# Every second low part of the experts' weights made by Pool in two operations

### What does this kernel compute?

```python
# LSTM over t (128 steps), n = 32 rows, D = H = 128
a = x_t @ Wx + b + prev_h @ Wh
c = sigmoid(f) * c + sigmoid(i) * tanh(g);  h = sigmoid(o) * tanh(c)
# FFN on the 32*128 vectors h: RMS norm, one shared expert, 2 of 8 routed experts
normed = h * rsqrt(mean(h**2) + 1e-8) * norm_weight
shared = relu(normed @ sw1 + sb1) @ sw2 + sb2               # 128 -> 512 -> 128
scores, idx = top_k(sigmoid(normed @ router_w.T), 2);  comb = scores / (sum + 1e-6)
routed = sum over e of comb[e] * (relu(normed @ ew1[e] + eb1[e]) @ ew2[e] + eb2[e])
out = x + shared + routed
```

### Which lines change?

The low parts of splits 5, 7, ..., 19 (eight of 128 x 512) are no longer made by DVE in one `scalar_tensor_tensor`. In the same step Pool multiplies the raw weights by the scale into a new f32 buffer `w_scaled`, and subtracts the high part from it. In Pool's program this stands behind the operations on the rms and ahead of the scatters of that step. The first routed unit waits for both engines' low parts.

```diff
+def by_pool(i):
+    return i >= 4 and i % 2 == 1
+def lows_done(n, pool=False):
+    return sum(len(SPLITS[i][2]) for i in range(n) if by_pool(i) == pool)
...
+        w_scaled = sb("w_scaled", [128, E // 2, 128])
...
@@ Pool, step s
+                i = s - SPLIT_AT - 1
+                if 0 <= i < len(SPLITS) and by_pool(i):
+                    layer, part, (k,) = SPLITS[i]
+                    before_it = lows_done(i, pool=True)
+                    by, into = ((w1_col, w1), (w2_unit, w2))[layer]
+                    pool.wait_ge(s_scales, SCALES)
+                    wait(pool, s_pool_lo, before_it)
+                    nc.gpsimd.tensor_tensor(w_scaled[:, :, :], raw(layer, part, k), by[:, 0:1].unsqueeze(2).broadcast_to([128, E // 2, 128]),
+                                            ALU.mult).then_inc(s_scaled, 1)
+                    pool.wait_ge(s_scaled, before_it + 1)
+                    pool.wait_ge(s_split_hi, splits_done(i + 1))
+                    nc.gpsimd.tensor_tensor(into[1][k][:, part, :], w_scaled[:, :, :], into[0][k][:, part, :],
+                                            ALU.subtract).then_inc(s_pool_lo, 1)
...
@@ DVE, step s
-                if SPLIT_AT < s <= SPLIT_AT + len(SPLITS):
+                if SPLIT_AT < s <= SPLIT_AT + len(SPLITS) and not by_pool(s - SPLIT_AT - 1):
...
@@ TensorE, layer 1
-                    pe.wait_ge(s_split_lo, splits_done(2))
+                    pe.wait_ge(s_split_lo, lows_done(2))
...
-                    pe.wait_ge(s_split_lo, splits_done(len(SPLITS)))
+                    pe.wait_ge(s_split_lo, lows_done(len(SPLITS)))
+                    pe.wait_ge(s_pool_lo, lows_done(len(SPLITS), pool=True))
```

More of the change, by code:

```diff
@@ L385, in adaln_ffn_kernel @@
         s_split_hi, s_split_lo = sem("weight_hi_done"), sem("weight_lo_done")
+        s_scaled, s_pool_lo = sem("weight_scaled"), sem("weight_lo_by_pool")
         s_bias = sem("gate_bias_step")
@@ L1113, in layer2 @@
                 if u == 0:
-                    pe.wait_ge(s_split_lo, splits_done(4))
+                    pe.wait_ge(s_split_lo, lows_done(4))
                     pe.wait_ge(s_part[1], PART_STEPS)
```

### What does the profiler show before the change?

The page is one execution under the profiler, slowest core; times in us unless marked ns, Lnnn a source line. Parts: engine busy times, 40 slices in busy tenths (PEclk is TensorE's granted clock), DMA queues, the critical chain, the costliest instruction groups (busy, mean ns, idle before and its releaser), DMA issues.

```text
span 442.2 us, 14647 instructions
## 1 busy us (share of the span) xinstructions
PE 366.5 (83%) x5523; PEld 321.8 (73%) x5523; DVE 321.5 (73%) x1283; ACT 216.3 (49%) x628; POOL 148.0 (33%) x238
## 2 busy tenths in 40 slices
PE   3766765777767798999998799999987998999991
PEld 2545554556655687999987689988976988999991
DVE  6588777897887488777689887688788644654483
ACT  2243435745766455666653456654645442444430
POOL 5010010012663002720573066274003736700561
PEclk9999999995955699999999999999999998999996
DMA  5572480091104012552443233334313525644221
GB/s 157 187 208 87 135 202 2 15 285 36 38 34 110 2 26 64 113 94 67 90 80 80 55 103 98 75 83 102 84 44 62 150 66 105 145 102 73 62 73 54
DMA packets 79901, 40.36 MB, mean 91 GB/s; under 512 B 36915, under 2 KB 76503, under 8 KB 79834
## 3 DMA queue, kind: packets, MB, share of 16 engines
q1 hardware_dynamic: 75706, 31.04, 29.5%
q0 software_dynamic: 3840, 7.87, 6.4%
q10 hardware_dynamic: 288, 0.52, 0.4%
HBM read 11.37 MB, written 19.66 MB: 70 GB/s over the span
## 4 chain that ended last, share of the span: by engine, by line
PE 47%; DVE 29%; ACT 9%; issue 8%; DMA 3%; POOL 3%; POOLq 0%; DVEq 0%; ACTq 0%
PE gate_ps L1001 7%; PE z_ps L1097 5%; PE z_ps L1100 5%; PE z_ps L1104 5%; PE z_ps L1101 5%; PE eo_ps L1135 5%; PE eo_ps L1131 4%; PE eo_ps L1132 4%; DVE h_lo L880 4%; ACT tanh_c L604 4%; DVE uv L919 4%; DVE gates L922 3%; PE gate_ps L961 3%; DVE h_a L927 3%; ACT gates L595 3%
## 5 line engine op out<-in xcount | busy, mean ns | idle before, releaser
L880 DVE SCALAR_TENSOR_TENSOR h_lo<-z_ps,h_hi 128x512 f16<-128x512 f32 x136 | 93.2, 686 | 37.1 <-ACT h_hi L583 36.1
L583 ACT ACTIVATE h_hi<-z_ps 128x512 f16<-128x512 f32 x136 | 80.4, 591 | 62.4 <-PE z_ps L1104 60.8
L1100 PE MATMUL z_ps<-x_parts,w 128*128 128x128 f16 x544 | 101.5, 223 | 0.0
L1104 PE MATMUL z_ps<-x_parts,w 128*128 128x128 f16 x544 | 101.1, 223 | 0.0
L1101 PE MATMUL z_ps<-x_parts,w 128*128 128x128 f16 x544 | 101.1, 223 | 0.0
L1131 PE MATMUL eo_ps<-w,h_hi 128*128 (+1 forms) x544 | 100.9, 222 | 0.0
L1135 PE MATMUL eo_ps<-w,h_lo 128*128 (+1 forms) x544 | 100.7, 222 | 0.2 <-issue 0.2
L1132 PE MATMUL eo_ps<-w,h_hi 128*128 (+1 forms) x544 | 100.6, 221 | 0.0
L1001 PEld LDWEIGHTS gate_ps<-h_a,wh_parts 128*128 128x128 f16 x1016 | 40.7, 100 | 61.7 <-DVE h_a L927 59.8
L1001 PE MATMUL gate_ps<-h_a,wh_parts 128*128 128x32 f16 x1016 | 47.4, 182 | 44.7 <-DVE h_a L927 44.4
L546 POOL DMA_INDIRECT x_sorted<-x_row,place x60 | 59.5, 991 | 56.1 <-DVE place L863 40.0
(11 more groups left out here) (185 smaller groups left out, 696.2 us busy)
## 6 DMA issues: line engine op xcount, KB each, us to landing
eo_sorted<-taken SPq DMA_DIRECT2D x19, 256.0 KB
x_sorted<-zeros SPq DMA_DIRECT2D x3, 1472.0 KB, 8.2
x_all<-in_x_dram SPq DMA_DIRECT2D x32, 64.0 KB
w_raw<-in_L_ffn_ew_dram SPq DMA_DIRECT2D x2, 1024.0 KB, 7.8
x_rows<-x_row SPq DMA_DIRECT2D x8, 256.0 KB, 2.7
out_dram<-x_all SPq DMA_DIRECT2D x32, 64.0 KB
x_sorted<-zeros SPq DMA_DIRECT2D x1, 1216.0 KB, 12.2
hs<-in_L_ffn_ew_dram SPq DMA_DIRECT2D x4, 256.0 KB, 4.1
```

The costliest lines, as they stand in the source:

```text
L583: nc.scalar.activation(h_hi[u % H_SLOTS][:, :], z_ps[u % Z_SLOTS][:, :], ACT.Relu).then_inc(s_relu, 1)
L880: nc.vector.scalar_tensor_tensor(h_lo[u % H_SLOTS][:, :], z_ps[u % Z_SLOTS][:, :], 0.0, h_hi[u % H_SLOTS][:, :], ALU.max, ALU.subtract).th ...
L1100: nc.tensor.matmul(out_k, w1[0][k][:, e, :], parts[:, 0, cols], start=False, stop=False, skip_group_check=True)
L1104: last = nc.tensor.matmul(out_k, w1[1][k][:, e, :], parts[:, 0, cols], start=False, stop=(k == KT - 1), skip_group_check=True)
```

### What were the times without the change?

| | |
|---|---|
| median of 3 runs | 440.62 us (440.61 to 444.72) |
| profiled execution: its time / its span | 444.35 us / 442.2 us |
| PE, DVE, ACT, POOL busy | 83%, 73%, 49%, 33% |
| 88.5 to 110 us: PE, DVE, POOL busy | 15.81, 18.16, 3.46 us |
| 110 to 134 us: PE, DVE, POOL busy | 17.02, 20.63, 14.43 us |
| 134 to 147 us: PE, DVE, POOL busy | 7.82, 9.72, 3.28 us |
| 147 to 190 us: PE, DVE, POOL busy | 40.48, 31.34, 13.89 us |
| the chain that ended last | PE 47%, DVE 29%, ACT 9%, issue 8%, POOL 3% |

### What was expected?

DVE was taken to carry the recurrent steps up to 134 us, then work fed by Pool. A 3 us gain, eaten by 5 us of interference, and scatters moved -1.8 to +5.3 us gave +4 us: 444.5 us, range 438 to 450.

### Did it help?

Change in run time: +3.1%.

The changed kernel takes 455.25 us (median of 4, 454.77 to 455.89) against 440.62 us before: 1.0313 times as long, 95% interval 1.0248 to 1.0378. The profiled executions stand 10.5 us apart (454.88 and 444.35 us, spans 452.9 and 442.2 us); the one of before is longer than most of its kind, by a wait late in the kernel that the last experiment looks at.

The account below looks back on a forecast made before the run.

Parts of the forecast that it names:

- The time that Pool's operations hold up DVE's: In the recurrent steps, sixteen Pool operations delay DVE's short ones by perhaps 0.3 us each, 5 us in all.
- late scatters: Between 110 and 137 us, four pairs against 5.4 us of spare Pool time move the last scatter by -1.8 to +5.3 us.
- the 0.66 us that the prediction names: Up to the 134th microsecond, a DVE low part of 0.66 us stands on the chain behind the step's own operations.
- What is taken off DVE gives back 3 us: Up to the 134th microsecond, eight of sixteen low parts off DVE return at most 5.6 us, counted as 3 us.
- A pair on Pool takes 0.9 to 2.7 us: Pool's two operations for one 512-column low part take 0.9 to 2.7 us, four pairs 3.6 to 10.7 us.
- Behind 147 us TensorE is busy and the shift reaches the end: After 147 us TensorE is 94% busy, so the shift reaches the end nearly whole: +4 us.
- The rival, pairs that run in DVE's gaps and 437 us: Pairs of 1.5 us or less in DVE's gaps: scatters keep their place, steps gain, about 437 us; no separate chance given.

Follow-up runs that it names:

- the last experiment: The kernel before and the changed kernel, both unchanged, each profiled once more for the time behind the recurrence: 440.63 us and 451.81 us.

### Why was the prediction wrong?

It forecast 444.5 us (438 to 450) and 455.25 us were measured. The direction and the list of mechanisms were right. The time that Pool's operations hold up DVE's was put at 5 us and measured at 12.3 us. That miss of 7.3 us is larger than the whole loss of 3.9 us that was forecast, and much of the weight lay on another mechanism, late scatters, which cost nothing.

- **The main cause: Pool's operations that read SBUF stop DVE's operations with two inputs in SBUF.** The prediction put this at 0.3 us for each of sixteen Pool operations, 5 us in all. Measured are 12.3 us, 0.8 us for each of the sixteen, in fourteen DVE operations that grew by 0.5 to 1.5 us each. Eleven of the fourteen two-input operations that started while Pool made a product or a subtraction were lengthened, the other three began in its last 0.3 us; three others, which read PSUM or one SBUF tensor (`h_lo`, `raw_logits`, `scores`) and began 0.39 to 1.00 us ahead of its end, kept their times. Outside this rule a pair of f32 `tensor_scalar` with one SBUF input took 1.14 us in place of 0.29 us beside a product, which makes 13.1 us in all. With memsets in place of Pool's arithmetic, at 16.9 in place of 19.7 us of Pool's time, 27 of 28 two-input operations that started beside them kept their times and the kernel took 443.98 us. With Pool's arithmetic added and nothing taken from DVE it took 453.78 us, the recurrence losing 12.6 us. The Trainium skill, SBUF — State Buffer, section "Who interferes with whom", says that a DVE instruction with two SBUF inputs contends with a GpSimd instruction that reads SBUF, and not with one that only writes it; these traces agree, an `h_b` of 0.19 us lasting 0.99 us and ending 0.05 us behind Pool's product.
- **The step that failed was the size of a held operation.** In the kernel before, an addition of Pool started at 122.95 us and took 0.64 us in place of 0.20 us. The DVE operation beside it, on the chain with the 0.66 us that the prediction names, takes 0.74 us in the timeline:

```profile
122.79 0.74 DVE L788 SCALAR_TENSOR_TENSOR b_raw<-part_mid,below,b_raw 96x512 f32<-96x512 bf16 x1
```

There the one that came second waited for the rest of the first, to 0.06 us behind its end. Applied the other way round, a DVE operation of 0.19 us must be ready to wait for the rest of a Pool operation of 1.05 or 1.42 us, and DVE was busy for 20.63 of the 24 us from 110 to 134 us, so there is nearly always one that comes second. In the changed kernel fifteen of the sixteen Pool operations held a DVE operation by over 0.5 us. Sixteen times 0.62 us, half of the two operations' mean of 1.24 us, would have been 9.9 us.
- **What is taken off DVE gives back 3 us.** It was 1.8 us, by the kernel in which nobody makes these eight low parts; putting them back on DVE beside Pool's arithmetic cost 2.1 us. The whole of a low part came back in two places only (0.64 us at step 36, 0.67 us at step 44), in the others 0.3 us or less.
- **Pool gets late with its scatters, by -1.8 to +5.3 us, and the first routed tile waits for it.** The last scatter did move from 136.06 to 146.36 us, but together with the recurrence, which had become slower by itself: TensorE's wait ahead of the first routed tile stayed at 1.4 us, and no wait of ScalarE for the rms shows in the stretch. The mechanism is real: with memsets, where the recurrence kept its pace, ScalarE waited 2.26 us for Pool's rms. In the changed kernel it cost nothing.
- **A pair on Pool takes 0.9 to 2.7 us.** Right: 1.05 + 1.42 us. Three subtractions took 1.15 or 1.16 us; the five of 1.48 to 1.69 us each began while a DVE operation with two inputs in SBUF had been under way for 0.07 us or more, and the rest of their time fits waiting for it. The Trainium skill, GPSIMD Engine Reference, section 3.1, has 2.6 cycles an element for such an operation and 1.2 GHz for the engine; the 1.11 us for 512 elements that follow, an estimate, lie near the 1.04 us of an undisturbed product.
- **Behind 147 us TensorE is busy and the shift reaches the end.** Right: 10.5 us at step 54, 10.6 us at step 127. A further 3 to 4 us in the medians fit a pause of TensorE past the recurrence, of 2.2 to 2.3 us in some executions of both kernels and absent in others; the prediction did not know of it, and why it falls into most executions of the changed kernel is open.
- **The rival, pairs that run in DVE's gaps and 437 us,** missed both of its conditions: a pair took 2.47 us where 1.5 us was asked, and fifteen of sixteen Pool operations met a DVE operation.

### What carries over to other kernels?

Before elementwise work goes from DVE to Pool, count the DVE operations with two SBUF inputs that run beside it, and look whether they are on the path: here those that came second waited for the rest of a Pool operation, so a chain of 0.2 us operations is a poor neighbour of one that takes 1 us. Here 5.9 us of DVE's work became 19.7 us of Pool's (its own waiting for DVE in it), and gave 1.8 us to lose 12.6 us. Take the size of such a hold from one collision in the trace of the kernel before, and apply it to the longer of the two operations.

### What did the runs show of the hardware that was not expected?

- Pool also holds another kind of DVE operation, and a memset is enough: the f32 `tensor_scalar` that makes `o_scaled` from one SBUF tensor went from 0.17 to 0.71 us beside two memsets of 0.54 us (1.06 us at most), while operations with two inputs beside it stayed at 0.19 us. Pool's arithmetic holds this kind too: with DVE making all low parts, a `tensor_scalar` (`mask`) that started 0.13 us into a product took 0.96 in place of 0.19 us.
- DVE could hold Pool too: the subtraction took 1.48 to 1.69 us where it began 0.07 us or more into a DVE operation with two inputs in SBUF and 1.15 or 1.16 us elsewhere, the product 1.03 to 1.07 us throughout.
- A pause of 2.2 us of TensorE was followed by a lower clock: after it, at 368 to 370 us of the kernel before as first profiled, the granted clock was 0.50, 1.2 GHz, against 1.00, 2.4 GHz, ahead of it. That execution's tail, from the start of the last `h_a`, was 103.5 us; tails without the pause were 100.4 to 100.8 us.
